# Scanning out of place: one set of PSUM banks for the decays and one for the states, in place of two sets scanned in place

**Trace summary.** One profiled execution on the slowest core, in us unless ns is written; L12 is line 12 of the kernel. 1 busy time (PEld: TensorE's weight loads), 2 busy tenths in 40 slices (PEclk: granted clock), 3 DMA queues, 4 the chain that ended last, 5 costly groups with the idle time before them and its releaser, 6 DMA issues.

```text
span 8858.5 us, 124845 instructions
## 1 busy us (share of the span) xinstructions
PE 7171.4 (81%) x26004; PEld 3706.3 (42%) x26004; DVE 8091.9 (91%) x13369; ACT 6119.3 (69%) x11880; POOL 6877.0 (78%) x4252
## 2 busy tenths in 40 slices
PE   7933388888888888888888888888888888888886
PEld 4721144444444444444444444444444444444443
DVE  8889499999999999999999999999999999999996
ACT  3510277777777777777777777777777777777775
POOL 4623488888888888888888888888888888888885
PEclk8755589999999999999999999999999999999998
DMA  7222355555555555555555555555555555555553
GB/s 296 72 22 26 68 153 162 154 157 152 151 161 154 155 155 147 162 152 158 152 149 162 154 156 153 150 160 154 156 155 147 162 153 156 154 149 161 154 155 89
DMA packets 674945, 1292.22 MB, mean 146 GB/s; under 512 B 97886, under 2 KB 112243, under 8 KB 674064
## 3 DMA queue, kind: packets, MB, share of 16 engines
q1 hardware_dynamic: 584296, 1086.78, 42.7%
q0 software_dynamic: 79968, 193.14, 8.9%
q10 hardware_dynamic: 9800, 2.99, 0.2%
HBM read 1057.38 MB, written 225.79 MB: 145 GB/s over the span
## 4 chain that ended last, share of the span: by engine, by line
PE 41%; DVE 20%; issue 14%; ACT 10%; POOL 1%; DMA 1%; DVEq 1%; ACTq 0%; SPq 0%; POOLq 0%
DVE HS L1553 11%; PE PSW L1507 8%; PE PSW L1513 8%; PE PSY L1402 4%; PE PSW L1471 4%; PE PSW L1474 4%; PE PSW L1480 4%; PE PSW L1465 4%; PE PSW L1501 2%; PE PSW L1524 2%; PE PSW L1519 2%; DVE st_f L1538 2%; DVE st_a L1538 2%; DVE LV L1602 1%; DVE st_l L1538 1%
## 5 line engine op out<-in xcount | busy, mean ns | idle before, releaser
L1089 POOL TENSOR_TENSOR DB<-DXR,BB 128x1024 f32<-128x1024 f32 x1568 | 3670.6, 2362 | 765.5 <-DVE HS L1553 378.8
L1553 DVE TENSOR_TENSOR_SCAN HS<-HS,last_h,DB 128x512 f32<-128x512 f32 x3136 | 3857.8, 1276 | 188.5 <-ACT HS L1234 109.9
L1234 ACT ACTIVATE HS<-DTR,a_rep 128x512 f32<-128x512 f32 x3136 | 2035.5, 685 | 167.3 <-DVE GS L1563 125.4
L1563 DVE TENSOR_TENSOR GS<-HS,CC 128x1024 f32<-128x1024 f32 x1568 | 1909.0, 1217 | 0.9
L1480 PE MATMUL PSW<-HAT,ff_w 128*128 128x512 f32 x1568 | 755.0, 615 | 102.1 <-ACT F L1378 93.0
L1402 PE MATMUL PSY<-GS,sel_y 128*32 128x512 f32 x6272 | 778.0, 605 | 43.9 <-issue 26.7
L1501 PE MATMUL PSW<-ident,H 128*128 128x128 f32 x784 | 192.3, 427 | 671.8 <-ACT RS L1287 601.6
L1507 PE MATMUL PSW<-H0T,in_w 128*128 128x512 f32 x1568 | 720.6, 602 | 6.2 <-ACT H0T L1296 5.4
L1495 PE MATMUL PSW<-ff_w,F 128*128 128x256 f32 x3136 | 709.3, 379 | 0.0
L1513 PE MATMUL PSW<-XCP,conv_d 128*128 128x512 f32 x1568 | 689.3, 592 | 0.0
L1495 PEld LDWEIGHTS PSW<-ff_w,F 128*128 128x128 f32 x3136 | 580.9, 190 | 70.8
(11 more groups left out here) (219 smaller groups left out, 14445.3 us busy)
## 6 DMA issues: line engine op xcount, KB each, us to landing
DTR<-dt_rows SPq DMA_DIRECT2D x1568, 256.0 KB, 3.5
DXR<-dx_rows SPq DMA_DIRECT2D x1568, 256.0 KB, 3.9
agg_table<-zeros SPq DMA_DIRECT2D x98, 520.0 KB, 8.6
dt_rows<-DT SPq DMA_DIRECT2D x196, 256.0 KB, 2.0
dx_rows<-DTX SPq DMA_DIRECT2D x196, 256.0 KB, 2.3
BB<-bc_rows SPq DMA_DIRECT2D x196, 256.0 KB, 3.8
CC<-bc_rows SPq DMA_DIRECT2D x196, 256.0 KB, 4.8
X<-in_x,idx POOLq DMA_INDIRECT x392
```

What stands on the lines that cost most here:

```text
L1089: c_pool.done(nc.gpsimd.tensor_tensor(DB[:, db_at(m1, s1), :, :], DXR[:, s1 % LDR, :].unsqueeze(1).broadcast_to([P, QN, CH]), BB[:, m1 % 2 ...
L1234: c_act.done(nc.scalar.activation(HS[:, s1 % 2, q, :], DTR[:, s1 % LDR, :], ACT.Exp, scale=a_rep[:, q, group(s1):group(s1) + 1]), f"a{q}_{ ...
L1553: c_dve.done(nc.vector.tensor_tensor_scan(hs[:, q, :], hs[:, q, :], DB[:, db_at(m, s), q, :], last_h[:, group(s), q:q + 1], ALU.mult, ALU. ...
L1563: c_dve.done(nc.vector.tensor_tensor(GS[:, gs_at(m, s), :, :], hs, CC[:, m % 2, :, :], ALU.mult), f"g{s}")
```

**Old kernel.**

- time, median of 3: 8866.81 us (8860.56 to 8869.64)
- profiled execution: its time, its span: 8860.56 us, 8858.5 us
- VectorE (DVE) busy: 8091.9 us, 91% of the span
- TensorE (PE) busy: 7171.4 us, 81%
- GpSimd (POOL) busy: 6877.0 us, 78%
- ScalarE (ACT) busy: 6119.3 us, 69%
- from 5000 to 8500 us: DVE, PE, POOL, ACT busy: 3290.33, 2983.47, 2918.64, 2650.14 of 3500 us
- all scans (3136): 3857.8 us, mean 1276 ns
- all products with C (1568): 1909.0 us, mean 1217 ns
- all exponentials of the recurrence (3136): 2035.5 us, mean 685 ns
- all products DB (1568): 3670.6 us, mean 2362 ns
- loads of DTR, of DXR: issue to landing, median: 3.5 us, 3.9 us

**Reference program.**

```python
N, D = 50000, 256
D_STATE = 16
...
dt = softplus(dbc[:, :DT_RANK] @ dt_proj_w.T + dt_proj_b)
A = -jnp.exp(A_log)
dA = jnp.exp(dt[:, :, None] * A)
dBx = (dt * xc)[:, :, None] * Bm[:, None, :]

def step(h, t):
    dA_t, dBx_t, C_t = t
    h = dA_t * h + dBx_t
    return (h, h @ C_t)
_, y = lax.scan(step, jnp.zeros((xc.shape[1], D_STATE)), (dA, dBx, Cm))
y = y + xc * D_param
```

**Modification.** The four banks are shared out anew: PSA (two banks, one for each half) takes the decays, HS (two banks) the states. The scan reads PSA and writes HS. ScalarE's exponential of half q for slot s+1 waits for the scan of half q of slot s, where both waited for the product of slot s-1. The scan of slot s waits for the product of slot s-1, which reads the same HS. SyncE's loads into a buffer wait for the second scan of the slot four before it, where the load of DTR waited for that slot's second exponential and the load of DXR for its DB; for slots 0 and 8 that wait is made one load earlier.

```diff
-        HS = ctx.enter_context(nc.psum_tensor("HS", [P, 2, QN, CH], F32))
+        PSA = ctx.enter_context(nc.psum_tensor("PSA", [P, QN, CH], F32))
+        HS = ctx.enter_context(nc.psum_tensor("HS", [P, QN, CH], F32))
...
                     if s1 % GH == 0:
                         sp.wait_ge(s_st_dt[s1 // GH], (c1 + 1) * 32)
-                        alone(sp)
-                    cb, sb_ = behind(c1, s1, LDR)
-                    c_act.wait(sp, cb, f"a1_{sb_}")
+                    else:
+                        cb, sb_ = behind(c1, s1, LDR)
+                        c_dve.wait(sp, cb, f"s1_{sb_}")
                     load(DTR[:, k, :], dt_rows[m1 % 2], s1).then_inc(s_ldt[k], 16)
-                    c_pool.wait(sp, cb, f"db{sb_}")
+                    if s1 % GH == GH - 1:
+                        cb, sb_ = behind(c1, s1, LDR - 1)
+                        c_dve.wait(sp, cb, f"s1_{sb_}")
                     load(DXR[:, k, :], dx_rows[m1 % 2], s1).then_inc(s_ldx[k], 16)
...
                     act.wait_ge(s_ldt[s1 % LDR], loads_of(c1, s1))
-                    cb, sb_ = behind(c1, s1, 2)
-                    c_dve.wait(act, cb, f"g{sb_}")
+                    cb, sb_ = behind(c1, s1, 1)
                     for q in range(QN):
-                        c_act.done(nc.scalar.activation(HS[:, s1 % 2, q, :], DTR[:, s1 % LDR, :], ACT.Exp,
+                        c_dve.wait(act, cb, f"s{q}_{sb_}")
+                        c_act.done(nc.scalar.activation(PSA[:, q, :], DTR[:, s1 % LDR, :], ACT.Exp,
                                                         scale=a_rep[:, q, group(s1):group(s1) + 1]), f"a{q}_{s1}")
...
                     c_pool.wait(dve, c, f"db{s}")
-                    hs = HS[:, s % 2, :, :]
+                    cb, sb_ = behind(c, s, 1)
+                    c_dve.wait(dve, cb, f"g{sb_}")
                     for q in range(QN):
                         c_act.wait(dve, c, f"a{q}_{s}")
                         c_dve.wait(dve, c - 1, f"last{s}")
-                        c_dve.done(nc.vector.tensor_tensor_scan(hs[:, q, :], hs[:, q, :], DB[:, db_at(m, s), q, :],
+                        c_dve.done(nc.vector.tensor_tensor_scan(HS[:, q, :], PSA[:, q, :], DB[:, db_at(m, s), q, :],
                                                                 last_h[:, group(s), q:q + 1], ALU.mult, ALU.add),
                                    f"s{q}_{s}")
...
-                                                     hs[:, :, CH - 1:CH]), f"last{s}")
+                                                     HS[:, :, CH - 1:CH]), f"last{s}")
...
-                    c_dve.done(nc.vector.tensor_tensor(GS[:, gs_at(m, s), :, :], hs, CC[:, m % 2, :, :], ALU.mult),
+                    c_dve.done(nc.vector.tensor_tensor(GS[:, gs_at(m, s), :, :], HS[:, :, :], CC[:, m % 2, :, :], ALU.mult),
                                f"g{s}")
```

**After the run.** The kernel now needs 1.8% more time.

The changed kernel takes 9036.05 us (median of 4, 9018.91 to 9041.68), against 8868.22 us before (median of 4): 168 us more, ratio 1.0185, 95% interval 1.0168 to 1.0203. The profiled execution took 9032.77 us, its span 9030.9 us.

A forecast was written before the change was run, and what follows sets the result against it. VectorE, busy 94% of the steady stage, bounds the kernel; two additions of 0.8 us make 1.6 us a chunk, x 98 = 157 us, taken as 140 us, so 9005 us; range 8925 to 9085 us.

The forecast's parts named there:

- The wait for the own product: VectorE's scan waits for the product of the slot before: 0.11 us lost in seven slots of a chunk, 0.8 us.
- the gap of 0.03 us: VectorE waiting for its own last instruction: scans end at 5033.20, the copy starts at 5033.23.
- The lost lead: ScalarE's second exponential for slot 8 waits for slot 7's second scan; exponentials at 5037.96 and their scan come 0.8 us later.
- what falls into waits: Part of the first addition falls where VectorE waits anyway, so 140 us was taken instead of 157 us.
- quicker scans: Scanning between PSUM tensors saves 0.06 us on each of 3136 scans, 188 us, giving 8820 us; chance of faster 0.06.
- The later loads: Later loads of DTR and DXR still land a slot before the scan; nothing counted.

**Why the prediction was right, and which of its steps missed.**

The prediction said 9005 us in a range of 8925 to 9085 us, from two added delays on VectorE, which is busy 94% of the steady stage: its scan must wait for its own product of the slot before, and ScalarE loses its lead. The measured time is 9036.05 us, and these two waits are the cause: put into the kernel before by themselves, with the scan still in place and the loads untouched, they cost 150 us (ratio 1.0175) of the 168 us of the whole change (1.0185, whose interval covers the former). But both terms were sized wrongly, in opposite directions: the first was too small, and of the second nearly all comes back.

**The wait for the own product: right cause, too small.** The prediction took 0.11 us for each of seven scans a chunk, 0.8 us. The count held (6.7 in the changed kernel), the size did not: such a scan starts 0.21 us after the product's end instead of 0.08 to 0.09 us before it, 0.30 us later, 2.0 us a chunk. The step that failed was to take the gap of 0.03 us from the small copy of the last column, which waits for the scan right ahead of it. The first scan of a slot has two more waits behind the one for the product, for its exponentials and for the last column of the chunk before. Both had long been met, but where the wait for the product stood ahead of them the gap was 0.21 us, and with the same wait moved behind them 0.03 to 0.04 us; the kernel then took 8979.79 us instead of 9036.05. So about 0.18 us of each gap came from the place in the list of waits, and 0.12 us from waiting at all. That the waits behind are worked through only after the first is met is the reading that fits; the runs show the effect of the order, not the steps inside. The Trainium skill (Perfetto Trace Analysis, Identifying Dependency Chains) says that an instruction that waits on several engines may have separate semaphore instructions inserted ahead of it. The trace agrees: the kernel before with the scan's wait for the product added has 1568 more instructions (126413 against 124845), one for each of its 1568 slots, and moving that wait in the changed kernel left their number as it was (126307).

The Trainium skill (VectorE: DVE Perf Modes, The DRAIN you can't avoid) says that an operation which nothing holds back starts before the pipe behind the one ahead has emptied, and that in a row of eight copies a semaphore after each cost nothing extra. The first agrees with this case's trace: with no wait the scan starts 0.08 us ahead of the recorded end of the product. The second does not hold for a scan behind a product: with a wait it starts 0.03 to 0.21 us behind that end. The measurement decides.

Four more scans a chunk, which follow other work of VectorE, start 0.09 us later with the added wait, wherever it stands. Behind the short reciprocal ahead of slot 4's scan, first before, then in the changed kernel:

```profile
5019.32 0.25 DVE L1580 RECIPROCAL rden<-rden 128x16 f32<-128x16 f32 x1
5019.59 2.47 DVE L1553 TENSOR_TENSOR_SCAN HS<-HS,last_h,DB 128x512 f32<-128x512 f32 x2
```

```profile
5108.50 0.25 DVE L1584 RECIPROCAL rden<-rden 128x16 f32<-128x16 f32 x1
5108.86 2.47 DVE L1557 TENSOR_TENSOR_SCAN HS<-PSA,last_h,DB 128x512 f32<-128x512 f32 x2
```

The scan started 0.02 us after the reciprocal's end before, and 0.11 us after it in the changed kernel. Four times 0.09 us is 0.36 us a chunk; the prediction had none of it.

**The lost lead: right place, but nearly all of it comes back.** The prediction said that the exponentials for slot 9 come 0.8 us later and the scan of slot 9 with them. Its own rows give a little more, 1.79 us less the absorbed 0.86, which is 0.93 us. With ScalarE's later start put alone into the kernel before, that scan waited 1.35 us instead of 0.56: 0.79 us. But the time rose by only 14 us (8879.93 us), not by 0.8 x 98 = 78. Most comes back at VectorE's next waits: one slot later it waits for ScalarE's softplus, and that wait was 1.09 us and fell to 0.59; the scan of slot 10 starts 0.22 us closer behind its predecessor. The softplus result itself was hardly later: ScalarE had waited 0.72 us for TensorE on the way to it, and that wait took up its delay. VectorE's softplus work started 17.41 us after the end of slot 7's second scan before, and 17.48 us after it with the lead gone. The prediction looked at the wait that it expected to grow and not at the next one.

**The two together cost more than in sum.** Put into the kernel before alone, VectorE's wait for its own product costs 73 us (8938.75 us) and the lost lead 14 us; together they cost 150 us. Each alone is softened by the same slack. Per chunk, VectorE waited 1.28 us for the softplus; the wait for the own product alone took that down to 0.41 us, the lost lead alone to 0.62, both together to 0.54. So 0.87 + 0.66 = 1.53 us was swallowed when the two were measured apart, and 0.74 us together: 0.79 us a chunk, over 98 chunks 77 us, is about the 63 us that the sum lacks (other waits moved too, up and down). The wait for the own product alone also shortened the wait for exponentials, from 1.23 to 0.65 us a chunk: ScalarE had a head start on the scans of slots 7 and 8, and their delays ran into the wait of slot 9. With the lead gone, ScalarE's run of table loads and silus starts behind the second scan of slot 7; from the end of that scan to the start of slot 9's scan it is then 6.38 us, with the lost lead alone, with both waits and in the changed kernel alike, against 5.58 before. VectorE's delays up to slot 7 are then passed on in full, and only the one at slot 8 falls into the 6.38 us. The same shows in the longer stretch from that scan's end to the softplus work: 17.41 us before, 16.38 with the wait for the own product alone, which so wins back 1.03 us a chunk, but 17.22 us with both waits. The wait for exponentials, 1.23 us a chunk before, rises to 1.63 us in the changed kernel.

**The total came near by luck.** Per chunk the changed kernel shows 2.0 us behind products, 0.36 us at the four other scans and 0.40 us more waiting for exponentials, less 0.76 us at the softplus and 0.22 us at the scan of slot 10: 1.8 us, where 168 us over 98 chunks is 1.7. The prediction had 0.8 + 0.8 us and deducted 17 us in all, 0.2 us a chunk, for what falls into waits. What it left out of the first term and what it left in of the second nearly cancelled.

**What was rightly left out.** Scanning from one tensor into another is neither quicker nor slower: 1277 ns a scan, 1276 in place, so the way in which the prediction said it could fail, by quicker scans, did not occur. The later loads cost nothing: put into the kernel before by themselves they gave a ratio of 0.9997 (0.9988 to 1.0006), and with the loads put back the changed kernel took 9033.26 us. GpSimd's growing wait for DXR is a wait that it had anyway for a free buffer, under another name.

**Left open:** the whole change against the two waits alone is 1.0185 against 1.0175, inside the intervals. The changed kernel with the loads put back and the kernel before with both waits differ only in scanning from one tensor into another or in place, and took 9033.26 us (9029.79 to 9036.06) and 9022.25 us (9020.54 to 9035.13); whether the last 0.1% is anything was not settled.

**What to carry to other kernels.**

Taking a second buffer away from the engine that is the bottleneck has a price even where that engine keeps its order: it must wait for itself, and here each such wait cost 0.12 us, or 0.30 us when two met waits stood behind it in the list. Put the wait that is met last directly ahead of the instruction. Before a delay is summed, follow the bottleneck to its next wait: if what it waits for there does not come later too, that slack gives back part of the delay, but only once, so two changes that are cheap apart can be dear together (here 73 and 14 us apart, 150 us together).

**What was not expected of the hardware.**

The order of the waits of one VectorE instruction matters: with the same waits, the gap behind a product was 0.21 us where the last one to be met stood first, and 0.04 us where it stood last, which was worth 56 us of 9036 in this kernel. A wait that is already met was not free either where VectorE's own work just ahead of the scan was short (a reciprocal of 0.25 us, or four small aggregations of 0.38 us together): those scans started 0.09 us later for one wait more.
